# Chunks 1 to 7 of the up projection by one level of Strassen's scheme, in an fp32 recurrence and expert kernel

## The chip, the core and the metric

The kernel runs on one core of a Trainium2 chip. The metric is device time in microseconds (us) of one execution. Engines are named as in the profile: PE multiplies matrices (PEld are its weight loads), DVE, ACT and POOL work elementwise, SP issues transfers. Each engine takes its instructions in the order in which they were written; between engines there are semaphores alone.

## What is computed

Inputs and outputs are fp32. The input is 8 rows of 256 tokens with 512 channels.

```python
x = x + _L0_xattn_ref(..., _layernorm(x), ctx_2048)      # a recurrence over time, per channel
x = x + _L0_ffn_ref(_layernorm(x), gate_w, w1, b1, w2, b2)

def _L0_ffn_ref(...):                                    # E = 8 experts, D = 512, DFF = 2048
    router_logits = x @ gate_w.T
    _, sel = jax.lax.top_k(router_logits.sum(axis=0), TOP_K)      # the same 2 experts for all tokens
    rw = jax.nn.softmax(router_logits[:, sel], axis=1)
    h = jax.nn.gelu(jnp.einsum('nd,kdf->knf', x, w1s) + b1s[:, None, :])
    y = jnp.einsum('knf,kfd->knd', h, w2s) + b2s[:, None, :]
    return jnp.einsum('nk,knd->nd', rw, y)
```

The second line, over 2048 tokens and two chosen experts, is the part that the change touches. Its first product is called **up**, its second **down**.

## The kernel before

The hidden dimension of the two experts is cut into NCH = 8 **chunks** of 512 columns (four tiles f of 128), the tokens into NB = 4 **blocks** n of 512. Numbers are split: each fp32 operand is scaled and written as a high and a low half-precision part (`xh`, `xl` for the normalised tokens, `w1h`, `w1l`, `w2h`, `w2l` for a chunk's weights, `hh`, `hl` for the hidden values), and each product is the sum of three matmuls, high by high, high by low and low by high, into one bank of PSUM. A matmul streams 512 columns. So the up tile f of a block is 4 (128-channel slices) x 3 = 12 matmuls (`up_tile`, L1082), and the down tile of 128 tokens is 4 x 3 = 12 as well (`down`, L1121): 48 and 48 for a block, 384 for a chunk.

Around each up tile ACT applies the activation into `g32` (L598) and writes `hh` (L602), and DVE writes `hl` (L941). Around each down tile DVE adds the result to the output in `xa` (L970); once per block it adds the second bias (L954). Down tiles go through three banks, so that the fourth tile of a block (t = 3) waits until DVE has added the second (t = 1): the wait on `acc_done` in L1128.

For the next chunk, SP loads 1 MB of `w1` and 1 MB of `w2` into `stage1` and `stage2`; DVE takes their largest absolute values (L900, L918), PE sums a square of these over the partitions, DVE makes scales of them (L824 to L834), ACT writes the high parts (L575, L579) and DVE the low ones (L838, L844).

The order is written out by hand in `walk_chunks` (L313), the same walk for PE, ACT and DVE: up of block n + 1, then down of block n, with the next chunk's preparation at fixed places. Chunk 0 begins at `start` with weights that come in four pieces. POOL works in the stage ahead of chunk 0 only (L418, L427, L433, L439), and has no instruction in the chunks.

## Time and profile before

| | us |
|---|---|
| median of 3 runs | 800.91 (800.28 to 801.02) |
| the profiled execution, its own time | 800.26 |
| its span, first to last instruction | 798.5 |
| PE busy | 734.1 (92%) |
| DVE busy | 415.0 (52%) |
| ACT busy | 296.5 (37%) |
| POOL busy | 87.3 (11%) |

The rows that the prediction uses are in the section on rows. Matmuls overlap in the pipeline: a row gives 0.38 us for one of 512 columns, while the next one starts some 0.22 us later, so the time of a stretch of matmuls is read from starts, not from lengths. The granted clock of PE is given in tenths of full speed on the page, as a share of 2.4 GHz in the windows.

### The profile page before, as it was taken

To read this page: it belongs to the slowest core of one execution; us is meant where nothing else is said; L and a number is where in the kernel's file an instruction comes from. 1 tells how busy PE (TensorE), PEld (TensorE's weight loads), DVE (VectorE), ACT (ScalarE), POOL (GpSimd) and SP (SyncE) were. 2 spreads that over 40 slices of the span, in tenths; PEclk is the share of its full clock that TensorE was granted. 3 is DMA by queue.
4 is the path that set the end of the run, shared out by engine and by line. 5 is a ranking of instruction groups with operands and counts; after the bars stand their busy time and mean duration, and the time that the engine had idled before them with its cause. 6 is when DMAs were issued, how large, how long until landed. Compare 5 with 4: busy or idle time off the path is not lost.

```text
span 798.5 us, 10394 instructions
## 1 busy us (share of the span) xinstructions
PE 734.1 (92%) x3513; PEld 356.8 (45%) x3513; DVE 415.0 (52%) x681; ACT 296.5 (37%) x459; POOL 87.3 (11%) x83
## 2 busy tenths in 40 slices
PE   3355669999999999999999999999999999999998
PEld 2335554444444444444444444444444444444443
DVE  6999977853346334733463345434552355333333
ACT  4456664453335333422243223322343335333330
POOL 2689950000000000000000000000000000000000
PEclk9565579999999999999999999999999999999999
DMA  9200005130002000200012000300030000000112
GB/s 316 109 2 0 1 1 181 57 106 0 1 2 106 0 1 0 75 30 0 0 31 74 0 0 0 105 0 0 0 105 0 0 0 1 0 1 8 46 52 105
DMA packets 17095, 30.27 MB, mean 38 GB/s; under 512 B 800, under 2 KB 2984, under 8 KB 17072
## 3 DMA queue, kind: packets, MB, share of 16 engines
q1 hardware_dynamic: 16896, 29.89, 10.8%
q8 instruction: 13, 0.21, 0.1%
q10 hardware_dynamic: 176, 0.09, 0.0%
q14 instruction: 10, 0.08, 0.0%
HBM read 25.78 MB, written 4.19 MB: 38 GB/s over the span
## 4 chain that ended last, share of the span: by engine, by line
PE 81%; POOL 7%; DVE 6%; issue 3%; DMA 2%; ACT 0%; SPq 0%; POOLq 0%; DVEq 0%
PE ps L1132 14%; PE ps L1134 14%; PE ps L1133 14%; PE ps L1089 13%; PE ps L1091 13%; PE ps L1090 13%; POOL arena_s L433 3%; POOL arena_t L418 2%; POOL arena_y L427 1%; DMA xa<-in_x_dram 1%; DVE arena_t L661 1%; DVE arena_t L669 1%; POOL arena_y L439 1%; DVE bn L629 1%; DVE arena_v L941 1%
## 5 line engine op out<-in xcount | busy, mean ns | idle before, releaser
L598 ACT ACTIVATE arena_t<-ps,bias,gsc 128x512 f32<-128x512 f32 x128 | 99.1, 774 | 339.0 <-PE ps L1091 339.0
L941 DVE SCALAR_TENSOR_TENSOR arena_v<-arena_t,scale,arena_v 128x512 f16<-128x512 f32 x128 | 95.0, 750 | 200.8 <-ACT arena_v L602 200.7
L1132 PE MATMUL ps<-arena_y,arena_v 128*128 128x512 f16 x512 | 194.1, 379 | 1.2 <-DVE xa L970 1.1
L1133 PE MATMUL ps<-arena_y,arena_v 128*128 128x512 f16 x512 | 194.0, 379 | 0.0
L1134 PE MATMUL ps<-arena_y,arena_v 128*128 128x512 f16 x512 | 194.0, 379 | 0.0
L1091 PE MATMUL ps<-xh,arena_y 128*128 (+1 forms) x496 | 188.0, 379 | 0.0
L1090 PE MATMUL ps<-xl,arena_y 128*128 (+1 forms) x496 | 188.0, 379 | 0.0
L1089 PE MATMUL ps<-xh,arena_y 128*128 (+1 forms) x496 | 188.0, 379 | 0.0
L970 DVE SCALAR_TENSOR_TENSOR xa<-ps,rwd,xa 128x512 f32<-128x512 f32 x128 | 95.4, 750 | 145.4 <-PE ps L1134 142.7
L602 ACT ACTIVATE arena_v<-arena_t,scale 128x512 f16<-128x512 f32 x128 | 92.4, 722 | 7.5 <-DVE scale L827 1.3
L1132 PEld LDWEIGHTS ps<-arena_y,arena_v 128*128 128x128 f16 (+1 forms) x512 | 50.1, 98 | 63.3 <-DVE xa L970 3.7
L1134 PEld LDWEIGHTS ps<-arena_y,arena_v 128*128 128x128 f16 (+1 forms) x512 | 50.1, 98 | 60.5
L1133 PEld LDWEIGHTS ps<-arena_y,arena_v 128*128 128x128 f16 (+1 forms) x512 | 50.1, 98 | 59.7
L1089 PEld LDWEIGHTS ps<-xh,arena_y 128*128 128x128 f16 x496 | 49.2, 99 | 57.5
L1091 PEld LDWEIGHTS ps<-xh,arena_y 128*128 128x128 f16 x496 | 48.5, 98 | 58.5
L1090 PEld LDWEIGHTS ps<-xl,arena_y 128*128 128x128 f16 x496 | 48.5, 98 | 57.6
L575 ACT ACTIVATE arena_y<-stage,scale 128x512 f16<-128x512 f32 x32 | 20.8, 711 | 77.8 <-DVE scale L827 77.8
L1027 PE MATMUL ps<-ident,arena_s 128*128 128x128 f32 x64 | 15.0, 378 | 22.7 <-POOL arena_s L433 22.7
L1009 PE MATMUL ps<-ident,arena_v 128*128 128x128 f32 x64 | 16.4, 407 | 15.5 <-DVE arena_t L654 14.1
L433 POOL TENSOR_SCALAR arena_s<-xa,nm,rs 128x512 f32<-128x512 f32 x16 | 27.4, 1714 | 5.7 <-ACT rs L525 5.7
L418 POOL TENSOR_TENSOR arena_t<-arena_t 128x512 f32<-128x512 f32 x16 | 24.4, 1524 | 11.8 <-DVE arena_t L663 11.7
L661 DVE TENSOR_TENSOR_SCAN arena_t<-decay,arena_t 128x514 f32<-128x514 f32 x16 | 25.6, 1600 | 0.1
(129 smaller groups left out, 490.6 us busy)
## 6 DMA issues: line engine op xcount, KB each, us to landing
stage<-in_L_ffn_w_dram SPq DMA_DIRECT2D x15, 1024.0 KB, 5.1
arena_v<-in_ctx_dram SPq DMA_DIRECT2D x4, 1024.0 KB, 14.1
out_dram<-xa SPq DMA_DIRECT2D x16, 256.0 KB, 2.0
xa<-in_x_dram SPq DMA_DIRECT2D x3, 1024.0 KB, 12.2
xa<-in_x_dram SPq DMA_DIRECT2D x4, 256.0 KB, 3.8
stage<-in_L_ffn_w_dram SPq DMA_DIRECT2D x4, 256.0 KB, 3.4
arena_t<-in_L_ffn_b_dram SPq DMA_DIRECT2D x2, 256.0 KB, 6.8
b1rows<-in_L_ffn_b_dram ACTq DMA_DIRECT2D x1, 64.0 KB
```

The lines of the kernel that those rows point to most:

```text
L418: nc.gpsimd.tensor_tensor(rows_of(ek, j), rows_of(ek, j), padded(s1, j)[:, :, 0:T], ALU.add).then_inc(den_done, 1)
L433: nc.gpsimd.tensor_scalar(x2n[:, t % 2, :], xa[:, t, :], nm[:, t:t + 1], rs2[:, t:t + 1], ALU.add, ALU.mult).then_inc(x2n_ready, 1)
L598: nc.scalar.activation(g32[:, f, :], psA[f], ACT.Gelu_apprx_tanh, scale=gsc[:, par, f:f + 1], bias=bias[:, par, f:f + 1]).then_inc(g_ready, 1)
L602: nc.scalar.activation(hh[:, n, f, :], g32[:, f, :], ACT.Identity, scale=scale[:, par, HID:HID + 1]).then_inc(hh_ready, 1)
L941: nc.vector.scalar_tensor_tensor(hl[:, bass.ds(n, 1), f, :].rearrange("p a t -> p (a t)"), g32[:, f, :], scale[:, par, HID:HID + 1], hh[:, ...
L970: nc.vector.scalar_tensor_tensor(xt, psB[t], rwd[:, par, tile:tile + 1], xt, ALU.mult, ALU.add).then_inc(acc_done, 1)
L1089: nc.tensor.matmul(psA[f], a_h, tokens(xh, k), start=(k == 0), stop=False)
L1090: nc.tensor.matmul(psA[f], a_h, tokens(xl, k), start=False, stop=False)
L1091: last = nc.tensor.matmul(psA[f], a_l, tokens(xh, k), start=False, stop=(k == CT - 1))
L1132: nc.tensor.matmul(psB[t], hid_h, w2h[:, par, f, :], start=(f == 0), stop=False)
L1133: nc.tensor.matmul(psB[t], hid_h, w2l[:, par, f, :], start=False, stop=False)
L1134: last = nc.tensor.matmul(psB[t], hid_l, w2h[:, par, f, :], start=False, stop=(f == FT - 1))
```

## The change

**Up in chunks 1 to 7.** The product of a 512 x 512 weight chunk with 1024 tokens is cut in two along the columns of the chunk, the channels, and the tokens, and done with seven products instead of eight. The work comes in 28 **groups** (chunk c, token pair j, tile i), each with two up tiles on two blocks. A group's seven `product`s, six matmuls each, go into three accumulators (`psU[i]`, `psP2`, `psP3`), and four down tiles, of other blocks whose hidden values are ready, stand between them. ACT copies three partial sums out (`p1_kept`, `p5_kept`, `u2_kept`), DVE adds three pairs of sums (`c12_ready`, `c22_ready`, `c11_ready`), and then come activation, high and low part as before.

**Forms.** Three sums of weight quarters per chunk, and one quarter replaced in place, are made in fp32 by POOL (`weight_forms`), and split into high and low parts with the rest: seven parts per chunk (WP), one scale for all. Three sums of token quarters (`T1F`, `T2F`, `T4F`) and a replaced one are made once, in four units (j, k) of ten POOL instructions each (`token_forms_of`), from the parts `xh` and `xl`; ACT writes their high parts (`high_tokens`), DVE their low ones (`low_tokens`). The fp32 forms lie in four buffers that are used again by the next unit, once the low part is written (`xfl_ready`).

**Chunk 0** keeps its up tiles (`plain`), in the old order of PE, and of its down only blocks 0 and 1 are in it; blocks 2 and 3 are the first groups' down tiles. In its course stand the preparation of chunk 1 and units 0 and 1 of the token forms on ACT and DVE; units 2 and 3 are in the first two groups.

**Small things.** The scale of `xh` is 512 instead of 1024, `b2b` has its own place, the second weights' parts are written in four pieces instead of one, one small DVE step per chunk is gone, and only pairs of chunks 3 to 6 are in a loop.

On POOL, behind the stage ahead of chunk 0:

```diff
+            def token_forms_of(j, k):
...
+                t1, t3, t2, t4 = xf32
+                unit = 2 * j + k
+                base = unit * 10
+                wait(pool, xfl_ready, unit * 4 - 3)
+                nc.gpsimd.tensor_tensor(t1, b12[0], b11[0], ALU.subtract).then_inc(xf_ready, 1)
+                nc.gpsimd.tensor_tensor(xlow, b12[1], b11[1], ALU.subtract).then_inc(xf_ready, 1)
+                pool.wait_ge(xf_ready, base + 2)
+                nc.gpsimd.tensor_tensor(t1, t1, xlow, ALU.add).then_inc(xf_ready, 1)
+                wait(pool, xfl_ready, unit * 4 - 2)
...
+            pool.wait_ge(up_mm, FT)
+            weight_forms(1)
+            for j in range(2):
+                for k in range(2):
+                    token_forms_of(j, k)
+            with pool.Fori(0, NCH - 2) as i:
+                weight_forms(i + 2)
```

On ACT:

```diff
+            def high_tokens(unit):
...
+                for n, (part, high_out, _) in enumerate(token_forms(unit // 2, unit % 2)):
+                    act.wait_ge(xf_ready, unit * 10 + (3, 6, 8, 10)[n])
+                    nc.scalar.activation(high_out, part, ACT.Copy).then_inc(xfh_ready, 1)
...
+            def plain():
+                start()
+                up(0, 0, 1)
+                act.wait_ge(sc_ready, 1 + NS)
+                for n in range(WP):
+                    if n >= 3:
+                        act.wait_ge(s_ready, n - 2)
+                    high_part(1, n)
+                for f in range(FT):
+                    high_w2(1, f)
+                up(0, 0, 2)
+                high_tokens(0)
+                high_tokens(1)
+                up(0, 0, 3)
```

On DVE:

```diff
+            def low_tokens(unit):
...
+                for n, (part, high_out, low_out) in enumerate(token_forms(unit // 2, unit % 2)):
+                    dve.wait_ge(xfh_ready, unit * 4 + n + 1)
+                    nc.vector.tensor_tensor(low_out, part, high_out, ALU.subtract).then_inc(xfl_ready, 1)
...
+            def plain():
...
+                up(0, 0, 2)
+                low_tokens(0)
+                begin_down(0, 0, 1)
+                collect(0, 0, 1, 0)
+                low_tokens(1)
+                for t in range(1, GB):
+                    collect(0, 0, 1, t)
+                up(0, 0, 3)
...
+            def group(c, par, j, i, first):
...
+                collect(cd, pd, nd, 0)
+                if first and j == 0:
+                    low_tokens(2 + i)
...
+                dve.wait_ge(c12_mm, g + 1)
+                dve.wait_ge(u2_kept, g + 1)
+                nc.vector.tensor_tensor(g32[:, 2, :], psP3, g32[:, 2, :], ALU.add).then_inc(c12_ready, 1)
+                low_of(c, par, j, i, 0, 2, 0, 1)
+                collect(cd, pd, nd, 1)
+                dve.wait_ge(u3_mm, g + 1)
+                dve.wait_ge(p5_kept, g + 1)
+                nc.vector.tensor_tensor(g32[:, 1, :], psU[i], g32[:, 1, :], ALU.add).then_inc(c22_ready, 1)
```

On PE:

```diff
+            def product(bank, i, weights, tokens, fresh, done):
...
+                for k in range(CT // 2):
...
+                    nc.tensor.matmul(bank, a_h, x_h[:, k, :], start=(fresh and k == 0), stop=False,
+                                     skip_group_check=True)
+                    nc.tensor.matmul(bank, a_h, x_l[:, k, :], start=False, stop=False,
+                                     skip_group_check=True)
+                    last = nc.tensor.matmul(bank, a_l, x_h[:, k, :], start=False, stop=(k == CT // 2 - 1),
+                                            skip_group_check=True)
+                last.then_inc(done, 1)
...
+                pe.wait_ge(g_ready, NB * FT + g * 4 - 3)
+                product(psU[i], i, a(0, 0), b(0, 0), True, p1_mm)
+                pe.wait_ge(g_ready, NB * FT + g * 4)
+                wait(pe, c12_ready, g)
+                product(psP3, i, s_of(S1F), t_of(T1F), True, p5_mm)
...
+                down_tile(cd, pd, nd, 0)
+                pe.wait_ge(p1_kept, g + 1)
+                product(psU[i], i, s_of(S2F), t_of(T2F), False, u2_mm)
+                pe.wait_ge(p5_kept, g + 1)
+                product(psP3, i, s_of(S4F), b(1, 1), False, c12_mm)
+                down_tile(cd, pd, nd, 1)
+                pe.wait_ge(u2_kept, g + 1)
+                product(psU[i], i, a(1, 0), b(0, 1), False, u3_mm)
+                wait(pe, c11_ready, g)
+                product(psP2, i, a(0, 1), b(1, 0), True, c11_mm)
+                down_tile(cd, pd, nd, 2)
+                pe.wait_ge(c22_ready, g + 1)
+                product(psU[i], i, a(1, 1), t_of(T4F), False, c21_mm)
+                down_tile(cd, pd, nd, 3)
```

**DVE, in chunk 0, at the down tiles of block 1.** Before, the low parts of a block's up tiles (L941) are followed by the bias and by the four additions of down tiles (L970); the rows without a tile compute addresses and waits.

```order
L941 SCALAR_TENSOR_TENSOR arena_v<-arena_t,scale,arena_v 128x512 [waits hh_ready]
L954 ISA [waits b2_done,acc_done]
L954 SCALAR_TENSOR_TENSOR xa<-arena_t,rw,xa 128x512
L966 REGISTER_ALU
L967 REGISTER_ALU [waits down_mm]
L970 SCALAR_TENSOR_TENSOR xa<-ps,rwd,xa 128x512 [waits acc_done,b2_done]
L966 REGISTER_ALU
```

Now the same place, with lines of the changed kernel (L1112 low parts, L1125 bias, L1142 additions of down tiles, L1024 low parts of the token forms, whose inputs are the fp32 forms in `decay`).

```order
L1112 SCALAR_TENSOR_TENSOR arena_v<-arena_t,scale,arena_v 128x512 [waits hh_ready] x4
L1024 TENSOR_TENSOR arena_t<-decay,arena_t 128x512 [waits xfh_ready]
L1024 TENSOR_TENSOR xl<-decay,xh 128x512 [waits xfh_ready]
L1024 TENSOR_TENSOR arena_t<-decay,arena_t 128x512 [waits xfh_ready] x2
L1125 SCALAR_TENSOR_TENSOR xa<-b2b,rw,xa 128x512 [waits b2_done,acc_done]
L1142 SCALAR_TENSOR_TENSOR xa<-ps,rwd,xa 128x512 [waits acc_done,b2_done,down_mm]
L1024 TENSOR_TENSOR arena_t<-decay,arena_t 128x512 [waits xfh_ready]
L1024 TENSOR_TENSOR xl<-decay,xh 128x512 [waits xfh_ready]
L1024 TENSOR_TENSOR arena_t<-decay,arena_t 128x512 [waits xfh_ready] x2
L1142 SCALAR_TENSOR_TENSOR xa<-ps,rwd,xa 128x512 [waits acc_done,b2_done,down_mm] x3
```

Unit 0 of the token forms stands ahead of the bias, unit 1 between the first addition of a down tile and the other three.

**POOL, its last instructions before.** After the last normalisations (L433) its program ends.

```order
L418 TENSOR_TENSOR arena_t<-arena_t 128x512 [waits s1_ready,keys_ready]
L427 TENSOR_TENSOR arena_y<-arena_t 128x512 [waits num_done,r_ready]
L433 TENSOR_SCALAR arena_s<-xa,nm,rs 128x512 [waits x2T_ready,rs2_ready]
L427 TENSOR_TENSOR arena_y<-arena_t 128x512 [waits num_done,r_ready]
L433 TENSOR_SCALAR arena_s<-xa,nm,rs 128x512 [waits x2T_ready,rs2_ready] x6
L85 UNCONDITIONAL_BRANCH
```

Now the place where unit 0 of the token forms ends (L544 to L551) and unit 1 begins (L532).

```order
L544 TENSOR_TENSOR decay<-decay,xh 128x512 [waits xf_ready]
L546 TENSOR_TENSOR decay<-decay,xl 128x512 [waits xf_ready]
L549 TENSOR_TENSOR decay<-xh,decay 128x512 [waits xf_ready]
L551 TENSOR_TENSOR decay<-decay,xl 128x512 [waits xf_ready]
L532 TENSOR_TENSOR decay<-xh 128x512 [waits xfl_ready]
L533 TENSOR_TENSOR mask<-xl 128x512
L535 TENSOR_TENSOR decay<-decay,mask 128x512 [waits xf_ready]
L537 TENSOR_TENSOR decay<-xh 128x512 [waits xfl_ready]
L539 TENSOR_TENSOR mask<-xl 128x512 [waits xf_ready]
L541 TENSOR_TENSOR decay<-decay,mask 128x512 [waits xf_ready]
```

The first step of unit 1 waits on `xfl_ready`, which DVE raises in unit 0's low parts (L1024).

**PE, from up to down.** Before, the last matmuls of a block's up, and the first of a down tile, in the loop's first pair of chunks.

```order
L1090 MATMUL ps<-xl,arena_y 128x512
L1091 MATMUL ps<-xh,arena_y 128x512
L1124 REGISTER_ALU
L1128 ISA [waits hl_ready,w2l_ready]
L1132 MATMUL ps<-arena_y,arena_v 128x512 [waits acc_done]
L1133 MATMUL ps<-arena_y,arena_v 128x512
L1134 MATMUL ps<-arena_y,arena_v 128x512
```

Now, in a group of chunk 1, the second half of the product that goes onto `psU[i]` (weights `wfh`, `wfl`, tokens in `arena_t`) and the first half of the next one.

```order
L1412 MATMUL ps<-arena_t,wfh 128x512
L1414 MATMUL ps<-arena_t,wfh 128x512
L1416 MATMUL ps<-arena_t,wfl 128x512
L1412 MATMUL ps<-xh,wfh 128x512 [waits p5_kept]
L1414 MATMUL ps<-xl,wfh 128x512
L1416 MATMUL ps<-xh,wfl 128x512
```

A product has six matmuls, and a wait of PE stands ahead of each product and each down tile, where it stood ahead of every twelve matmuls.

## Rows read from the trace of the kernel before

**Rows 1.** The page: span, busy times, fortieths of the span, granted clock.

```profile
span 798.5 us, 10394 instructions
PE 734.1 (92%) x3513; PEld 356.8 (45%) x3513; DVE 415.0 (52%) x681; ACT 296.5 (37%) x459; POOL 87.3 (11%) x83
PE   3355669999999999999999999999999999999998
PEclk9565579999999999999999999999999999999999
```

**Rows 2.** Windows: stretch, its length, busy us (instructions) by engine, clock, DMA.

```profile
300.00:400.00 100.00, 99.96 (x466) 45.31 (x465) 44.78 (x64) 32.61 (x43) 0.00 (x0) 1.00 0.06 21
```

**Rows 3.** Timeline of PE: start, length, line; one up, a down's start, the end.

```profile
161.63 0.38 PE L1089 MATMUL ps<-xh,arena_y 128*128 x1
...
171.77 0.38 PE L1091 MATMUL ps<-xh,arena_y 128*128 x1
171.98 0.38 PE L1132 MATMUL ps<-arena_y,arena_v 128*128 128x512 f16 x1
...
794.68 0.38 PE L1134 MATMUL ps<-arena_y,arena_v 128*128 128x512 f16 x1
```

**Rows 4.** Timeline of PE at chunk 0's first down; idle time and releaser in brackets.

```profile
157.39 0.38 PE L1134 MATMUL ps<-arena_y,arena_v 128*128 128x512 f16 x1
158.89 0.39 PE L1132 MATMUL ps<-arena_y,arena_v 128*128 128x512 f16 x1 [1.12 <-DVE xa L970]
```

**Rows 5.** Timeline of DVE in chunk 0.

```profile
145.03 2.35 DVE L844 SCALAR_TENSOR_TENSOR arena_y<-stage,scale,arena_y 128x2048 f16<-128x2048 f32 x1 [2.08 <-ACT arena_y L579]
...
150.76 2.74 DVE L941 SCALAR_TENSOR_TENSOR arena_v<-arena_t,scale,arena_v 128x512 f16<-128x512 f32 x4
...
157.42 2.07 DVE L970 SCALAR_TENSOR_TENSOR xa<-ps,rwd,xa 128x512 f32<-128x512 f32 x3
...
163.66 2.08 DVE L838 SCALAR_TENSOR_TENSOR arena_y<-stage,scale,arena_y 128x512 f16<-128x512 f32 x3 [0.52 <-ACT arena_y L575]
```

**Rows 6.** Timeline of ACT in chunk 0.

```profile
150.93 0.72 ACT L602 ACTIVATE arena_v<-arena_t,scale 128x512 f16<-128x512 f32 x1
162.91 2.56 ACT L575 ACTIVATE arena_y<-stage,scale 128x512 f16<-128x512 f32 x4 [11.26 <-DVE scale L827]
...
167.27 0.76 ACT L598 ACTIVATE arena_t<-ps,bias,gsc 128x512 f32<-128x512 f32 x1
...
168.76 0.76 ACT L598 ACTIVATE arena_t<-ps,bias,gsc 128x512 f32<-128x512 f32 x1
```

**Rows 7.** POOL's groups by line: count, busy, mean ns, idle before.

```profile
L427 POOL TENSOR_TENSOR arena_y<-arena_t 128x512 f32<-128x512 f32 x16 | 18.9, 1183 | 0.0
```

**Rows 8.** Timelines of DVE, then of POOL, in the stage before chunk 0.

```profile
20.36 0.72 DVE L669 SCALAR_TENSOR_TENSOR arena_t<-arena_t,ebonus 128x512 f32<-128x512 f32 x1
...
20.60 1.53 POOL L418 TENSOR_TENSOR arena_t<-arena_t 128x512 f32<-128x512 f32 x1 [2.35 <-DVE arena_t L663]
...
111.19 0.77 POOL L433 TENSOR_SCALAR arena_s<-xa,nm,rs 128x512 f32<-128x512 f32 x1 [1.52 <-ACT rs L525]
```

**Rows 9.** DVE's groups by line and form.

```profile
L970 DVE SCALAR_TENSOR_TENSOR xa<-ps,rwd,xa 128x512 f32<-128x512 f32 x128 | 95.4, 750 | 145.4 <-PE ps L1134 142.7
L941 DVE SCALAR_TENSOR_TENSOR arena_v<-arena_t,scale,arena_v 128x512 f16<-128x512 f32 x128 | 95.0, 750 | 200.8 <-ACT arena_v L602 200.7
...
L654 DVE TENSOR_TENSOR arena_t<-arena_t,ps 128x512 f32<-128x512 f32 x16 | 10.8, 676 | 0.0
```

**Rows 10.** Windows of 1 us: where the granted clock fell and rose.

```profile
120.00:121.00 1.00, 0.85 (x3) 0.68 (x4) 0.11 (x2) 0.00 (x0) 0.00 (x0) 0.50 0.00 0
...
122.00:123.00 1.00, 1.00 (x4) 0.43 (x3) 0.93 (x5) 0.00 (x0) 0.00 (x0) 0.50 0.00 0
123.00:124.00 1.00, 1.00 (x6) 0.42 (x5) 0.93 (x5) 0.12 (x1) 0.00 (x0) 0.99 0.09 27
```

**Rows 11.** The page's DMA issues: count, KB each, median us to landing.

```profile
stage<-in_L_ffn_w_dram SPq DMA_DIRECT2D x15, 1024.0 KB, 5.1
```

More of the change, by code:

```diff
@@ L50 @@
 C_MAX = 15.0
-X_SCALE = 1024.0
+X_SCALE = 512.0
 def wait(eng, sem, value):
@@ new lines, in walk_chunks, with group_of, down_of @@
+        def walk_chunks(eng, plain, chunk):
+            plain()
+            chunk(1, 1, True)
+            chunk(2, 0, False)
+            with eng.Fori(0, NCH // 2 - 2) as i:
+                chunk(2 * i + 3, 1, False)
+                chunk(2 * i + 4, 0, False)
+            chunk(NCH - 1, 1, False)
+        def group_of(c, j, i):
+            return (c - 1) * 4 + j * 2 + i
+        def down_of(c, par, j, i):
+            n = 2 * (1 - j) + i
+            return (c, par, n) if j else (c - 1, 1 - par, n)
@@ new lines, in activate_one @@
+            def activate_one(c, par, j, i, order, slot, m, half, scaled):
+                u = NB * FT + group_of(c, j, i) * 4 + order
+                f, n = 2 * m + i, 2 * j + half
+                nc.scalar.activation(g32[:, slot, :], scaled, ACT.Gelu_apprx_tanh,
+                                     scale=gsc[:, par, W1:W1 + 1], bias=bias[:, par, f:f + 1]).then_inc(g_ready, 1)
+                act.wait_ge(g_ready, u + 1)
+                act.wait_ge(down_mm, c * TILES + n * GB + GB)
+                nc.scalar.activation(hh[:, n, f, :], g32[:, slot, :], ACT.Identity,
+                                     scale=scale[:, par, HID:HID + 1]).then_inc(hh_ready, 1)
@@ L623, in _, with chunk @@
+            def chunk(c, par, first):
+                for j in range(2):
+                    for i in range(2):
+                        group(c, par, j, i, first)
+            walk_chunks(act, plain, chunk)
         @block.vector
@@ L955, in add_b2, with begin_down @@
                                                ALU.mult, ALU.add).then_inc(b2_done, 1)
-            def down(c, par, n):
+            def begin_down(c, par, n):
                 if n == 0:
@@ L974, in _, with chunk @@
+            def chunk(c, par, first):
+                for j in range(2):
+                    for i in range(2):
+                        group(c, par, j, i, first)
             dve.sem_inc(acc_done, TILES)
-            walk_chunks(dve, up, down, early_w1, early_w2, prepare, start)
+            walk_chunks(dve, plain, chunk)
+            for n in range(2, NB):
+                down(NCH - 1, 1, n)
         @block.tensor
@@ L1121, in down @@
             def down(c, par, n):
[L1123 to L1125 removed]
                 for t in range(GB):
[L1127 to L1135 removed]
+                    down_tile(c, par, n, t)
@@ new lines, in down_tile @@
+            def down_tile(c, par, n, t):
+                since = 2 if t % 2 else GB
+                pe.wait_ge(acc_done, (c + 1) * TILES + n * GB + t - since + 1)
+                for f in range(FT):
+                    hid_h = hh[:, bass.ds(n, 1), f, t * P:(t + 1) * P].rearrange("p a t -> p (a t)")
+                    hid_l = hl[:, bass.ds(n, 1), f, t * P:(t + 1) * P].rearrange("p a t -> p (a t)")
+                    nc.tensor.matmul(psB[t], hid_h, w2h[:, par, f, :], start=(f == 0), stop=False)
+                    nc.tensor.matmul(psB[t], hid_h, w2l[:, par, f, :], start=False, stop=False)
+                    last = nc.tensor.matmul(psB[t], hid_l, w2h[:, par, f, :], start=False, stop=(f == FT - 1))
+                last.then_inc(down_mm, 1)
@@ L1137, in _, with chunk @@
+            def chunk(c, par, first):
+                for j in range(2):
+                    for i in range(2):
+                        group(c, par, j, i, first)
             keep_clock(16)
             pe.sem_inc(down_mm, TILES)
-            walk_chunks(pe, up, down, nothing, nothing, prepare, start)
+            walk_chunks(pe, plain, chunk)
+            pe.wait_ge(hl_ready, NCH * NB * FT)
+            for n in range(2, NB):
+                down(NCH - 1, 1, n)
 _INS = ['x', 'ctx_2048', 'L0_xattn_time_decay', 'L0_xattn_time_first', 'L0_ffn_gate_w', 'L0_ffn_w1', 'L0_ffn_b1',
```

341 lines of the change are left out of this document (250 added, 91 removed).

## The prediction

> **What bounds the kernel now.** I read the page first, for its busy shares and slices, then the windows of the chunks, then PE's timeline at the seams. The page shows PE at nine tenths or more from the eighth of its forty slices to the last, at full clock, and no other engine near that [rows 1]. A window in the middle has PE busy for 99.96 of 100 us, with DVE at 45 and ACT at 33 [rows 2]. PE's starts tell the price of a matmul: an up of 48 begins at 161.63, and the down behind it at 171.98 [rows 3], so 10.35/48 = 0.2156 us each, seam included, although a wait stands there. The only idle time of PE that I find in the chunks is at chunk 0's first down: 157.39, next start 158.89, where 0.22 was due, so 1.28 lost to an addition by DVE (1.12 by the bracket) [rows 4]. The last matmul starts at 794.68 [rows 3] and the span ends at 798.5 [rows 1]. So whatever takes matmuls out of the chunks shortens the kernel, as long as PE stays the engine that the others follow.
>
> **What is removed.** Two up tiles on two blocks are 8 block products of 6 matmuls; now it is 7. A group has 42 + 48 = 90 matmuls in place of 96. With 28 groups 168 matmuls go: 168 x 0.2156 = **36.2 us**, all of it on PE's path. Tail and the stage ahead of chunk 0 keep their order.
>
> **The groups.** A group lasts 90 x 0.2156 = 19.4 us. In it ACT has three copies and four pairs of activation and high part. Pairs follow each other every 1.49 us [rows 6], copies take some 0.7 (the L575 row gives 0.64 a step): 8.1 us. DVE has four additions of down tiles and four low parts at 0.75, three adds with an input in PSUM at 0.68 [rows 9], and the bias: 8.8 us. The preparation comes on top, at most eight DVE steps of 0.67 [rows 5] and seven ACT steps: both fit. What matters is lateness. I walked the heaviest group (four low weight parts and four `w2` parts on DVE), from its start on PE: DVE is through the weight parts and the bias at 4.5, the first down tile is added at 5.4 to 6.2, the `w2` parts end at 8.9, the c12 add at 9.6, ACT's pair at 11.2, its low part at 11.9, the second down tile at 12.6, the c22 add at 13.3. PE asks for c22 at 15.5: 2.2 us of slack. The last activation ends at 17.9, and PE asks for it at 20.7. Each copy has a product and a down tile behind it, 3.9 us, for one step of ACT. So I cost the groups at nothing, with DVE's lead of 2 us as cover; where it is gone, the loss is what exceeds it. Landing of weights (5.1 us, [rows 11]) has a whole group. The extra waits of PE I cost at nothing too, by the seam of rows 3; the bound is below, under C.
>
> **Chunk 0, first down.** DVE took `w2`'s low part in one piece of 2.35 from 145.03 and began the next low parts at 150.76 [rows 5]. In pieces it starts when ACT's first quarter is there and ends 0.8 earlier, and one tiny step is gone. What is then late is ACT: its last high part starts at 150.93 and ends at 151.65 [rows 6], so DVE's four low parts end at 152.5 instead of 153.4, and all that follows is **0.85** earlier. PE idles 0.4 instead of 1.3.
>
> **Chunk 0, second down.** Here I expect a new stall. With 0.85 off, ACT begins chunk 1's parts at 162.07 (162.91 before) [rows 6]: seven and four steps at 0.64 end at 169.1, where before the four and the long one let the next activation begin at 167.27 [rows 6]. Four pairs of 1.45 end at 174.9, then unit 0's high parts. DVE follows: low part of the last tile until 175.7, the first low token part until 176.4. Only then may POOL write its first buffer again, since unit 1 has no other. Unit 0 itself was ready long before. PE meanwhile starts this down at 171.98 - 0.85 = 171.1 and wants its fourth tile at 171.1 + 36 x 0.2156 = 178.9. That tile needs DVE's addition of the second, and in DVE's queue that stands behind the whole of unit 1: ten POOL steps.
>
> How long is a POOL step? L427, two fp32 inputs, is 1.18 [rows 7]. No row has half-precision inputs. The lower end is a step with one input, 0.77 [rows 8], the upper one a step of two inputs beside DVE: one that starts at 20.60, while DVE's step of 0.72 (two SBUF inputs) is under way from 20.36, takes 1.53 [rows 8], that is 0.35 more. I take 1.18, since the inputs are two, plus 0.35 for each of seven DVE steps with two SBUF inputs that fall into that stretch (three low parts of unit 0, the bias, three of unit 1), plus 0.1 for each of six steps that wait on the one before: 11.8 + 2.5 + 0.6 = 14.9. From 176.5 that is 191.4; ACT's last high part until 192.2, DVE's low part until 193.1, the addition until 193.8, PE at 193.9. The stall is **15.0**. Ends: ten steps at 0.77 and 0.6 give 8.3 in place of 14.9, a stall of 8.4; all steps at 1.53 give 15.9, a stall of 16.0.
>
> After it PE will be cold. After the sparse work ahead of chunk 0 the granted clock stands at 0.50 from 120 to 123 us, though PE works, and then at 0.99 [rows 10]: 3 us at 1.2 GHz instead of 2.4, so **1.5** lost; the lower end of this cost is 0, if 15 us without work don't make it fall.
>
> Unit 2 on POOL then runs during up of block 3 and is ready when the first group asks; unit 3 begins with unit 2's first low part, 7.7 into the first group, and has until 5 us into the second, 16.8 us: enough for 14.9. In the first group DVE has four more low parts, so that c22 is ready at 14.0 of 15.5: no stall, 1.5 of cover.
>
> The SBUF side has a rule of its own. A POOL step whose time rises beside DVE, as 1.18 to 1.53 above [rows 7, 8], is what the Trainium skill, page "SBUF — State Buffer", section "Who interferes with whom", describes: a DVE instruction with two SBUF inputs shares a read port with POOL as an exclusive lock, and who comes second waits for the whole of the other. The rows agree as far as they go: 0.35 is about what was left of the 0.72 that DVE had begun. My sum counts what the rows show; the rule, taken for whole steps, adds 2.8 and gives 783.2 (B below).
>
> **Sum.** Against the profiled execution: 800.26 - 36.2 - 0.85 + 15.0 + 1.5 = 779.7. The median of the runs was 0.65 above that execution, so **780.4**.
>
> **Rivals.**
> A: POOL's steps are short, as 0.77 of a step with one input: the stall is 8.4, the kernel 774. For it: nothing else needs POOL then. Against it: every two-input row is 1.18 or more.
> B: each of the seven DVE steps holds POOL up for its whole length, 0.75 [rows 9], instead of 0.35: 7 x 0.4 = 2.8 more, 783.2. For it, the row of 1.53; against it, that DVE mostly waits for POOL there and comes second.
> C, the slow side: at each wait of PE the pipeline empties, that is, it loses the 0.38 - 0.22 = 0.16 by which a row outlasts its successor's start [rows 3]. A group has 11 seams: 28 x 11 x 0.16 = 49, giving 830. It decides from about 4.5 seams a group (20.6 of net gain, 0.73 per group, at 0.16 each). Against it: the seam at 171.98 costs nothing.
> D: hand-offs eat the slack. If the c22 add, or the activation before it, comes 2.5 us later than I walked, PE loses 0.3 per group, 28 x 0.3 = 8: 789. For it: DVE's queue is fixed and it serves two chains; against it: slack of 1.5 to 2.8 everywhere.
> That the change doesn't do what it says would show as eight products per group; the seven calls are there.
>
> **How the numbers follow.** Forecast 0.64 (776 to 784), A 0.09, B 0.10, C 0.04, D 0.13. The likeliest is 780.4. From 772 to 789 it leaves out C, the far part of D, and an A without a cold clock: about 0.15. A measurement of this kernel tells 0.2%, 1.6 us, from no change. All cases but C are faster: 0.95; slower is C, 0.04; between them 0.01.
>
> **What would show it.** Seven products per group, each line of them 392 times, starts 0.216 apart; windows of the groups with PE at 99.9 and groups of 19.4 us; a first-down stall of about 0.4. One stall of PE near 179, in front of the fourth down tile, released by DVE's addition, with POOL idle until 176.5 and then busy without a break, and a clock of 0.5 for about 3 us behind it. I am wrong if POOL's steps are far from 1.2 to 1.5, if the stall lies elsewhere or PE idles in each group, or if chunk 0's stall is absent.

## The result, and the profile after

| | us |
|---|---|
| median before, the same chip | 800.88 (800.28 to 801.02) |
| median after | 789.21 (788.44 to 791.33) |
| ratio | 0.9858 (95%: 0.9846 to 0.9871) |
| profiled execution of after, its span | 788.68, 786.9 |

The kernel is faster, by 11.7 us (1.4%) instead of the 20.5 that I forecast, and 0.2 us outside the range. The page of after answers to [rows 1]; after the five lines on the span come two groups of matmuls.

```profile
span 786.9 us, 9734 instructions
PE 702.0 (89%) x3345; PEld 340.9 (43%) x3345; DVE 518.4 (66%) x819; ACT 374.1 (48%) x604; POOL 179.3 (23%) x151
PE   3355569965799999999999999999999999999998
...
POOL 3689960545754020002000200020002000000000
PEclk9556768989799999999999999999999999999999
...
L1416 PE MATMUL ps<-xh,arena_y 128*128 128x512 f16 x168 | 63.7, 379 | 0.0
...
L1416 PE MATMUL ps<-arena_t,wfl 128*128 128x512 f16 x112 | 42.4, 379 | 0.0
```

PE has 3345 instructions, 168 fewer. In the slices PE has a new dip, from the ninth to the eleventh of forty (157 to 216 us), and the granted clock is down in the ninth and the eleventh; behind that the rows read as before. Each line of a product has 168 + 112 matmuls here, and 112 more in two smaller groups: 392, that is seven products in each of 28 groups.

PE's timeline shows where it stood still. The first two pairs are the last start ahead of a stall and the first behind it, then comes a wait in the first group of chunk 1, and the end; the brackets give idle time and releaser.

```profile
157.38 0.38 PE L1390 MATMUL ps<-arena_y,arena_v 128*128 128x512 f16 x1
165.20 0.61 PE L1388 MATMUL ps<-arena_y,arena_v 128*128 128x512 f16 x1 [7.44 <-DVE xa L1142]
...
187.75 0.38 PE L1390 MATMUL ps<-arena_y,arena_v 128*128 128x512 f16 x1
202.05 0.61 PE L1388 MATMUL ps<-arena_y,arena_v 128*128 128x512 f16 x1 [13.93 <-DVE xa L1142]
...
233.42 0.39 PE L1412 MATMUL ps<-arena_t,arena_y 128*128 128x512 f16 x1 [0.47 <-DVE arena_t L1212]
...
783.12 0.38 PE L1390 MATMUL ps<-arena_y,arena_v 128*128 128x512 f16 x1
```

The first pair answers to [rows 4], the last line to the last one of [rows 3]: the last matmul starts 11.56 us earlier than before. Three windows (the columns as in [rows 2], the clock is the third number from the end), behind the first stall, behind the second, and in the middle of the chunks:

```profile
163.00:169.00 6.00, 3.80 (x9) 1.34 (x10) 2.71 (x4) 0.00 (x0) 2.67 (x3) 0.50 0.01 3
...
202.00:206.00 4.00, 3.95 (x10) 1.47 (x11) 0.65 (x1) 0.00 (x0) 3.84 (x5) 0.50 0.00 0
300.00:400.00 100.00, 100.00 (x466) 45.56 (x465) 61.26 (x87) 46.10 (x67) 5.63 (x5) 1.00 0.06 22
```

Behind both stalls the granted clock is 0.50, that is 1.2 of 2.4 GHz; in the middle it is busy for 100.00 of 100 us. With 0.2156 us a matmul the time is accounted for as follows. "Cold" is what the starts at half clock, 0.43 apart, cost over 0.2156.

| | forecast | measured |
|---|---|---|
| matmuls removed | -36.2 | -36.2 |
| first down of chunk 0 | -0.85 | 7.60 idle instead of 1.28: +6.3 |
| cold clock behind it | 0 | +1.9 |
| second down of chunk 0 | +15.0 | +14.1 |
| cold clock behind it | +1.5 | +2.25 |
| groups | 0 | +0.6, once (233.42) |
| sum on 800.26 | 779.7 | 789.2; its own time is 788.68 |

Half a microsecond stays unassigned. So 9.0 of the 9.5 us between this forecast and the accounted sum are the first down and the cold clock there. DVE's timeline at both places answers to [rows 5]; L1112 are low parts of hidden tiles, L1086 and L1131 small steps, L1125 the bias, L1142 additions of down tiles. L1024, in a bracket further down, are low parts of token forms.

```profile
139.89 4.76 DVE L1112 SCALAR_TENSOR_TENSOR arena_v<-arena_t,scale,arena_v 128x512 f16<-128x512 f32 x4
...
150.93 1.14 DVE L1086 SCALAR_TENSOR_TENSOR q<-q,mb 128x1 f32<-128x1 f32 x1
152.00 6.52 DVE L1112 SCALAR_TENSOR_TENSOR arena_v<-arena_t,scale,arena_v 128x512 f16<-128x512 f32 x4
...
160.82 1.08 DVE L1131 TENSOR_SCALAR rwd<-rwc,descale 128x16 f32<-128x16 f32 x1
161.93 1.71 DVE L1125 SCALAR_TENSOR_TENSOR xa<-b2b,rw,xa 128x512 f32<-128x512 f32 x1
163.74 2.07 DVE L1142 SCALAR_TENSOR_TENSOR xa<-ps,rwd,xa 128x512 f32<-128x512 f32 x3
...
201.26 1.39 DVE L1142 SCALAR_TENSOR_TENSOR xa<-ps,rwd,xa 128x512 f32<-128x512 f32 x2
```

Block 0's low parts take 4.76 instead of 2.74, block 1's 6.52 instead of 2.74 [rows 5], a step of one column 1.14 instead of 0.16, the bias 1.71 instead of 0.75. The additions, with one input in PSUM, keep their 2.07 for three, but start at 163.74 instead of 157.42: 6.32 later, which is all that PE stands longer there (7.60 for 1.28). POOL at the same time, where L515 to L521 are weight forms and L532 to L551 token forms:

```profile
140.81 1.62 POOL L515 TENSOR_TENSOR arena_s<-stage 128x512 f32<-128x512 f32 x1 [23.76 <-DMA stage<-in_L_ffn_w_dram]
...
152.01 1.16 POOL L532 TENSOR_TENSOR decay<-xh 128x512 f32<-128x512 f16 x1
153.12 1.61 POOL L533 TENSOR_TENSOR mask<-xl 128x512 f32<-128x512 f16 x1
...
160.78 1.09 POOL L544 TENSOR_TENSOR decay<-decay,xh 128x512 f32<-128x512 f32 x1
...
185.04 1.54 POOL L532 TENSOR_TENSOR decay<-xh 128x512 f32<-128x512 f16 x1 [19.21 <-DVE arena_t L1024]
...
198.26 1.42 POOL L551 TENSOR_TENSOR decay<-decay,xl 128x512 f32<-128x512 f32 x1
```

Weight forms run beside block 0's low parts, unit 0 from 152.01 beside block 1's. POOL's steps are longer as well, 1.6 beside DVE against 1.1 to 1.2 alone. Unit 1 fills 185.04 to 199.68, in which the last row ends.

### The profile page after: what moved, and what is told of

The parts are those of the page before. It is cut to its first block, busy times and chain, and to the rows that moved or that the text cites. A ratio compares the mean times of both kernels' runs of the same rounds, so it can differ in the third digit from the quotient of the medians.

```text
span 786.9 us, 9734 instructions
## 1 busy us (share of the span) xinstructions
PE 702.0 (89%) x3345; PEld 340.9 (43%) x3345; DVE 518.4 (66%) x819; ACT 374.1 (48%) x604; POOL 179.3 (23%) x151
## 4 chain that ended last, share of the span: by engine, by line
PE 75%; DVE 10%; POOL 8%; ACT 3%; issue 3%; DMA 1%; SPq 0%; DVEq 0%; POOLq 0%; ACTq 0%
PE ps L1388 13%; PE ps L1389 13%; PE ps L1390 13%; PE ps L1412 10%; PE ps L1416 10%; PE ps L1414 10%; POOL arena_s L476 3%; POOL arena_t L461 2%; DVE arena_v L1112 2%; POOL arena_y L470 1%; DVE arena_t L828 1%; DVE bn L796 1%; DVE arena_t L836 1%; DMA xa<-in_x_dram 1%; POOL arena_y L482 1%
## 5 line engine op out<-in xcount | busy, mean ns | idle before, releaser
L1142 DVE SCALAR_TENSOR_TENSOR xa<-ps,rwd,xa 128x512 f32<-128x512 f32 x128 | 95.4, 748 | 73.1 <-PE ps L1390 72.3
L735 ACT ACTIVATE arena_t<-arena_t,bias,gsc 128x512 f32<-128x512 f32 x84 | 68.1, 811 | 104.4 <-DVE arena_t L1212 53.7
L1388 PEld LDWEIGHTS ps<-arena_y,arena_v 128*128 128x128 f16 x512 | 50.4, 99 | 83.9 <-DVE xa L1142 22.4
L739 ACT ACTIVATE arena_v<-arena_t,scale 128x512 f16<-128x512 f32 x112 | 81.0, 723 | 4.9
L515 POOL TENSOR_TENSOR arena_s<-stage 128x512 f32<-128x512 f32 x7 | 9.7, 1382 | 317.1 <-DMA stage<-in_L_ffn_w_dram 317.1
L1390 PEld LDWEIGHTS ps<-arena_y,arena_v 128*128 128x128 f16 x512 | 50.5, 99 | 61.4 <-issue 1.9
L1389 PEld LDWEIGHTS ps<-arena_y,arena_v 128*128 128x128 f16 x512 | 50.4, 99 | 60.9 <-issue 1.7
L1416 PE MATMUL ps<-xh,arena_y 128*128 128x512 f16 x168 | 63.7, 379 | 0.0
L1414 PE MATMUL ps<-xl,arena_y 128*128 128x512 f16 x168 | 63.7, 379 | 0.0
L1412 PE MATMUL ps<-xh,arena_y 128*128 128x512 f16 x168 | 63.6, 379 | 0.0
L752 ACT ACTIVATE arena_t<-ps 128x512 f32<-128x512 f32 x28 | 16.7, 598 | 62.4 <-PE ps L1416 62.4
L768 ACT ACTIVATE arena_t<-ps 128x512 f32<-128x512 f32 x28 | 16.7, 598 | 58.5 <-PE ps L1416 58.5
L1412 PE MATMUL ps<-arena_t,wfh 128*128 128x512 f16 x112 | 42.4, 379 | 0.0
L1414 PE MATMUL ps<-arena_t,wfh 128*128 128x512 f16 x112 | 42.4, 379 | 0.0
L1416 PE MATMUL ps<-arena_t,wfl 128*128 128x512 f16 x112 | 42.4, 379 | 0.0
L735 ACT ACTIVATE arena_t<-ps,bias,gsc 128x512 f32<-128x512 f32 x28 | 21.8, 778 | 32.0 <-PE ps L1416 32.0
L1207 DVE TENSOR_TENSOR arena_t<-ps,arena_t 128x512 f32<-128x512 f32 x28 | 19.3, 688 | 22.9 <-PE ps L1416 22.9
```

The lines of the kernel that those rows point to most:

```text
L735: nc.scalar.activation(g32[:, slot, :], scaled, ACT.Gelu_apprx_tanh, scale=gsc[:, par, W1:W1 + 1], bias=bias[:, par, f:f + 1]).then_inc(g_ ...
L739: nc.scalar.activation(hh[:, n, f, :], g32[:, slot, :], ACT.Identity, scale=scale[:, par, HID:HID + 1]).then_inc(hh_ready, 1)
L1142: nc.vector.scalar_tensor_tensor(xt, psB[t], rwd[:, par, tile:tile + 1], xt, ALU.mult, ALU.add).then_inc(acc_done, 1)
L1207: nc.vector.tensor_tensor(g32[:, 2, :], psP3, g32[:, 2, :], ALU.add).then_inc(c12_ready, 1)
L1388: nc.tensor.matmul(psB[t], hid_h, w2h[:, par, f, :], start=(f == 0), stop=False)
L1389: nc.tensor.matmul(psB[t], hid_h, w2l[:, par, f, :], start=False, stop=False)
```

## The experiments

The theory: a POOL step that reads SBUF and a DVE step with two SBUF inputs do not run at the same time, so each waits for the other, and DVE's lateness is handed on to PE by the order of DVE's queue. A first rival: the losses have to do with the new order of the instructions, not with POOL. A second: POOL slows DVE only by being busy, whatever its steps do. A third, after the first four runs: the collision holds PE back by itself, whatever DVE's order. All medians stand beside the kernel before on the same chip (800.3 to 801.0).

**POOL's steps alone, in the kernel before.** Nothing of the change is in this kernel, but for 14 POOL steps with two inputs, where the changed kernel has its forms; nobody reads what they write.

```diff
...
+            pool.wait_ge(up_mm, FT)
+            for i in range(4):
+                nc.gpsimd.tensor_tensor(place[i], xh[:, i, 0:GT], xh[:, i, GT:2 * GT], ALU.subtract).then_inc(more, 1)
+            pool.wait_ge(mx_done, FT + 3)
+            for i in range(10):
+                pool.wait_ge(more, 4 + i)
+                nc.gpsimd.tensor_tensor(place[i % 4], xh[:, i % 4, 0:GT], xl[:, i % 4, GT:2 * GT],
...
```

> The kernel before, with fourteen POOL steps added that read two SBUF inputs each (four after the first up, ten in a chain once the first weight bounds of chunk 1 are there) and write buffers nobody reads again. Theory (a POOL step that reads SBUF and a DVE step with two SBUF inputs keep each other out): the four low parts of block 1 take over 5 us instead of 2.74, PE's idle time at chunk 0's first down grows from 1.3 to 7 to 9 us, a cold clock adds about 2, the kernel comes to 807 to 810. Rival (the stall comes from the new order of ACT and DVE, POOL only happens to be there): no change, 800.9, idle 1.3.

Measured: **812.42** (811.87 to 813.03), ratio 1.0147 (1.013 to 1.0164). DVE's timeline in this run (L953 low parts of block 1, L972 and L966 a small step and the bias, L982 additions), then the first start of PE behind its stall:

```profile
156.00 5.42 DVE L953 SCALAR_TENSOR_TENSOR arena_v<-arena_t,scale,arena_v 128x512 f16<-128x512 f32 x4
...
163.87 1.09 DVE L972 TENSOR_SCALAR rwd<-rwc,descale 128x16 f32 x1
165.25 1.44 DVE L966 SCALAR_TENSOR_TENSOR xa<-arena_t,rw,xa 128x512 f32 x1 [0.30 <-DVE rwd L972]
166.82 2.07 DVE L982 SCALAR_TENSOR_TENSOR xa<-ps,rwd,xa 128x512 f32<-128x512 f32 x3
```

```profile
168.29 0.61 PE L1144 MATMUL ps<-arena_y,arena_v 128*128 128x512 f16 x1 [8.81 <-DVE xa L982]
```

The low parts take 5.42 where they took 2.74, the small step 1.09 for 0.29, the bias 1.44 for 0.75; the additions keep their time. PE stands for 8.97 us. It is the stall of the changed kernel, and 1.4 us more, with none of the change around it, so the first rival falls. The run was 2 to 5 us over what I expected: 1.3 us of waiting ahead of the first down tile was not in the sum, the stall came out at the top of its 7 to 9, and the cold clock cost 2.2 for my 2.

**POOL busy, but only writing.** The same places, with 42 fills in place of the 14 steps; nobody reads them.

```diff
...
+            for i in range(12):
+                wait(pool, more, i)
+                nc.gpsimd.memset(place[i % 4], 1.0).then_inc(more, 1)
+            pool.wait_ge(mx_done, FT + 3)
+            for i in range(30):
+                pool.wait_ge(more, 12 + i)
+                nc.gpsimd.memset(place[i % 4], 1.0).then_inc(more, 1)
```

> As the run with added POOL steps, over about the same time, but with 42 POOL fills, which write SBUF and read nothing. Theory (it is the reading that collides): DVE's four low parts of block 1 stay at 2.7 us, the first down's idle time at 1.3, the kernel at 800.9. Rival (any work of POOL, or its writes, slows DVE): idle 5 us or more, 805 to 810.

Measured: **801.47** (801.12 to 802.16), ratio 1.001 (1.0 to 1.002). DVE's timeline at the same place:

```profile
151.22 2.74 DVE L953 SCALAR_TENSOR_TENSOR arena_v<-arena_t,scale,arena_v 128x512 f16<-128x512 f32 x4
...
156.41 0.66 DVE L972 TENSOR_SCALAR rwd<-rwc,descale 128x16 f32 x1
157.37 0.75 DVE L966 SCALAR_TENSOR_TENSOR xa<-arena_t,rw,xa 128x512 f32 x1 [0.30 <-DVE rwd L972]
```

The low parts take 2.74 and the bias 0.75, as without POOL, although POOL is busy from 150.10 to 167.55. Only some steps with one tensor input are longer (0.66 for 0.29 above), and PE waits 1.95 us there for 1.28. So it is POOL's reading that collides with DVE's second input, and the second rival falls. The account by two inputs does not cover that small step: POOL's fills lengthen it to 0.66, its reading steps to 1.09. What the Trainium skill says on the page "SBUF — State Buffer", section "Who interferes with whom", agrees with the two runs: a DVE instruction with two SBUF inputs contends with a GpSimd (POOL) instruction that reads SBUF, not with one that only writes it.

**Unit 0 behind the first down.** In the changed kernel, the token forms wait for two more additions of DVE.

```diff
+            pool.wait_ge(acc_done, TILES + 2)
             for j in range(2):
                 for k in range(2):
                     token_forms_of(j, k)
```

> The changed kernel, with one wait more: POOL starts unit 0 of the token forms when DVE has made the second addition of chunk 0's first down. Theory (POOL's reads held up DVE's low parts there): the idle time at the first down falls from 7.6 to about 2.8 (the three weight forms ahead still cost 2), the cold clock behind it (1.9) goes, the second stall stays at 13 to 16: 782 to 783. Rival (unit 0 is needed early, or the stall has another cause): 789 or more.

Measured: **784.42** (784.0 to 785.33), ratio 0.9799 (0.9783 to 0.9815), 4.8 less than the changed kernel. DVE's timeline (block 1's low parts, then chunk 1's low weight parts), and PE's two stalls:

```profile
151.94 2.73 DVE L1113 SCALAR_TENSOR_TENSOR arena_v<-arena_t,scale,arena_v 128x512 f16<-128x512 f32 x4
...
165.16 3.84 DVE L1018 SCALAR_TENSOR_TENSOR arena_y<-stage,scale,arena_y 128x512 f16<-128x512 f32 x3 [0.53 <-ACT arena_y L669]
168.92 4.71 DVE L1018 SCALAR_TENSOR_TENSOR wfl<-arena_s,scale,wfh 128x512 f16<-128x512 f32 x3
```

```profile
159.60 0.39 PE L1389 MATMUL ps<-arena_y,arena_v 128*128 128x512 f16 x1 [1.88 <-DVE xa L1143]
...
197.72 0.61 PE L1389 MATMUL ps<-arena_y,arena_v 128*128 128x512 f16 x1 [17.09 <-DVE xa L1143]
```

The low parts are back at 2.73, PE stands for 2.04 instead of 7.60, and its starts behind that are 0.216 apart: no cold clock. But unit 0 now meets chunk 1's low weight parts (3 in 3.84 and 3 in 4.71 us, 2.08 each three before), and the second stall is 17.25 instead of 14.08. So 3.2 of the 7.4 us that the first down gains come back, and the time is 1.4 to 2.4 us over what I expected.

**The additions first, at the second down.** In the changed kernel, unit 1's low parts stand behind DVE's four additions instead of behind the first.

```diff
                 begin_down(0, 0, 1)
-                collect(0, 0, 1, 0)
-                low_tokens(1)
-                for t in range(1, GB):
+                for t in range(GB):
                     collect(0, 0, 1, t)
+                low_tokens(1)
                 up(0, 0, 3)
```

> The changed kernel, but DVE makes all four additions of chunk 0's second down before the low parts of unit 1 of the token forms; nothing else moves. Theory (PE waits for an addition that stands behind unit 1 in DVE's queue): the second stall falls from 14.1 to about 3.7, unit 1 is still ready before the first group asks; with the clock warm 776.6, with a cold clock 778.8. Rival (unit 1 is what PE needs anyway): the stall moves to the first group and the time stays at 788 to 789.

Measured: **781.01** (779.79 to 781.5), ratio 0.9747 (0.9731 to 0.9764). PE's first starts behind its second stall and behind a wait in chunk 1:

```profile
193.21 0.61 PE L1387 MATMUL ps<-arena_y,arena_v 128*128 128x512 f16 x1 [3.67 <-DVE xa L1142]
...
226.24 0.39 PE L1411 MATMUL ps<-arena_t,arena_y 128*128 128x512 f16 x1 [1.37 <-DVE arena_t L1211]
```

The second stall is 3.83 where 3.7 was expected; so it hung on ten POOL steps only because they stood ahead of an addition in DVE's queue. The total is 2 to 4 us worse than expected: the clock fell behind this shorter stall too (5.1 us of cold clock in all), and unit 2 now meets block 3's low parts and the first group, where PE waits 0.37 and 1.53 us, 0.64 before.

**The additions first, at the first down.** POOL's program stays; only DVE's order changes.

```diff
...
                 early_w1(1)
-                up(0, 0, 1)
-                early_w2(1)
-                down(0, 0, 0)
+                begin_down(0, 0, 0)
+                collect(0, 0, 0, 0)
+                collect(0, 0, 0, 1)
+                early_w2(1)
+                collect(0, 0, 0, 2)
+                up(0, 0, 1)
+                collect(0, 0, 0, 3)
```

> The changed kernel with one order changed, DVE's at chunk 0's first down: bias and the first two additions ahead of W2's bound and of block 1's low parts. POOL's program and all the rest stay, so DVE's low parts of block 1 still run beside unit 0 at 1.4 us or more each. The theory: the first stall (7.60 us) and its cold clock (1.87 us) go, though the collision stays. The second stall's end hangs on unit 1, which follows the low parts of block 2 behind it, so a part comes back there, as in the run with unit 0 later (3 us there): 788.7 - 9.5 + 0 to 5 = 779 to 784. The rival (the stall is the collision's own and not the order's): 787 or more.

Measured: **784.78** (784.65 to 785.04), ratio 0.9797 (0.978 to 0.9813). Block 1's low parts on DVE, then the first start of PE behind the only stall in chunk 0:

```profile
160.39 5.75 DVE L1112 SCALAR_TENSOR_TENSOR arena_v<-arena_t,scale,arena_v 128x512 f16<-128x512 f32 x4
```

```profile
198.20 0.61 PE L1392 MATMUL ps<-arena_y,arena_v 128*128 128x512 f16 x1 [19.15 <-DVE xa L1142]
```

The low parts still take 5.75 us beside unit 0, yet the first stall is gone altogether, the 1.28 of before included (PE's starts run on at 0.2156 to 178.67), because PE does not need them until its second down begins, at 171.12. The collision by itself costs PE nothing there; the third rival falls. The second stall is 19.31: PE comes there 9.1 us earlier, unit 1 begins only 3.9 us earlier (181.19), so 5.2 of the 9.5 come back, a little more than the 5 that I allowed: the time is 0.8 us over the range.

**Both orders, and the tokens earlier.** As the last run, and at the second down the additions too, with unit 0's parts ahead of chunk 1's weights. POOL's program is that of the changed kernel.

```diff
...
                 new_scales(1, 1)
+                begin_down(0, 0, 1)
+                low_tokens(0)
+                collect(0, 0, 1, 0)
+                collect(0, 0, 1, 1)
                 for n in range(WP):
                     low_part(1, 1, n)
-                for f in range(FT):
-                    low_w2(1, 1, f)
                 up(0, 0, 2)
-                low_tokens(0)
...
+                low_tokens(1)
+                collect(0, 0, 1, 2)
+                collect(0, 0, 1, 3)
                 up(0, 0, 3)
+                for f in range(FT):
+                    low_w2(1, 1, f)
```

On ACT `high_tokens(0)` stands behind `up(0, 0, 1)`.

> POOL's program is that of the changed kernel, step for step; only DVE's and ACT's orders in chunk 0 change: a down's first two additions ahead of the low parts that PE does not need yet, unit 0's high and low parts ahead of chunk 1's weights. The theory (the collision with POOL is a cost only where a slowed DVE step stands ahead of one that PE waits for): DVE's low parts beside POOL stay at 1.6 us, but both stalls go (7.60 and 14.08 us, and 1.87 and 2.25 us of cold clock behind them), 788.7 - 25.8 = 762.9, plus 0 to 3 us where chunk 1's first group waits for unit 1's low parts: 763 to 767. The rival (the collision itself holds PE back, whatever the order): the first stall stays at 5 to 8 us, with its cold clock, 771 or more.

Measured: **775.54** (774.79 to 776.02), ratio 0.9684 (0.9668 to 0.97). Both stalls of chunk 0 are gone. The 8 to 12 us over my number lie where I had not looked, at the start of chunk 1:

```profile
199.01 0.61 PE L1393 MATMUL ps<-arena_y,arena_v 128*128 128x512 f16 x1 [3.32 <-DVE arena_v L1112]
...
218.72 0.61 PE L1417 MATMUL ps<-arena_t,arena_y 128*128 128x512 f16 x1 [4.93 <-DVE arena_t L1217]
```

Block 3's low parts, in front of the first group's first down tile, met unit 2 (6.23 us for four), and so did W2's four, which this order puts behind them (6.20) and which hold up the group's additions: 3.47 and 5.09 us, and 3.7 of cold clock.

**Unit 0's first steps ahead of chunk 0.** On top of that, three of unit 0's ten steps follow the stage ahead at once.

```diff
...
+            pool.wait_ge(xl_ready, 2 * GB)
+            token_forms_of(0, 0, 0)
             pool.wait_ge(up_mm, FT)
             weight_forms(1)
+            token_forms_of(0, 0, 1)
...
```

> As the run with the changed orders, and the first three of unit 0's ten POOL steps stand behind the stage ahead (at 117 us, where DVE's steps read PSUM and one input of SBUF) instead of behind the weight forms. The theory: unit 0 is done three or four us earlier, so what is left of a wait ahead of chunk 1's first group shrinks by up to that: 762.5 to 765. The rival (POOL slows what DVE does at 117 to 121 us, on which the first weight load hangs): chunk 0 begins 1 to 3 us later and the time is that much over the other run's.

Measured: **773.58** (772.64 to 774.97), ratio 0.9669 (0.9653 to 0.9685). The first of them on POOL:

```profile
116.79 1.16 POOL L533 TENSOR_TENSOR decay<-xh 128x512 f32<-128x512 f16 x1
```

It takes 1.16, with half-precision inputs, and the three are done at 120.4; chunk 0's first matmul starts at 128.57, within 0.1 of the changed kernel's 128.47. But what was left stood in the first group, and stays: 6.30 and 0.44 us of stall there, 1.64 ahead of it. The gain is 2 us; my 762.5 to 765 had left that stall out.

**W2's low parts earlier.** DVE does them ahead of unit 1's low parts, while POOL waits.

```diff
...
                 up(0, 0, 2)
+                for f in range(FT):
+                    low_w2(1, 1, f)
                 low_tokens(1)
...
                 up(0, 0, 3)
-                for f in range(FT):
-                    low_w2(1, 1, f)
```

Two of the low weight parts also go ahead of the two additions.

> As the run with unit 0's first steps ahead, but chunk 1's four low parts of W2 stand ahead of unit 1's low parts on DVE, so that they no longer meet unit 2 on POOL (6.21 us there) in front of the first group's additions. The theory (a slowed DVE step costs what it stands in front of): the 6.3 us that PE waits in chunk 1's first group for an addition of DVE go, and the 1.9 us of cold clock behind them; the 1.6 us ahead of that group's first down tile and some tenths stay: 773.6 - 8.2 = 765.4, 764 to 768. A rival (the first group's wait is ACT's, held by unit 2's steps on POOL): 772 or more.

Measured: **769.02** (768.21 to 769.36), ratio 0.9596 (0.958 to 0.9612). DVE's W2 parts (L1016), and block 3's low parts (L1117), which still meet unit 2:

```profile
185.59 2.73 DVE L1016 SCALAR_TENSOR_TENSOR arena_y<-stage,scale,arena_y 128x512 f16<-128x512 f32 x4
...
191.96 6.22 DVE L1117 SCALAR_TENSOR_TENSOR arena_v<-arena_t,scale,arena_v 128x512 f16<-128x512 f32 x4
```

W2's parts are at 2.73 and the first group's stall is gone, as expected; the wait ahead of the group is 3.47 instead of the 1.6 that I expected, since DVE reaches block 3's low parts 2.5 us later (191.96 for 189.45). With 2.9 us of cold clock behind it the time is 1.0 over the range.

**What is left.** Block 3's first two low parts go ahead of unit 1's, the last two additions behind block 3's, and in the first two groups the token forms stand behind the third copied-out sum on ACT and behind the additions on DVE.

```diff
...
-                low_tokens(1)
-                collect(0, 0, 1, 2)
-                collect(0, 0, 1, 3)
-                up(0, 0, 3)
+                up(0, 0, 3, range(2))
+                low_tokens(1)
+                up(0, 0, 3, range(2, FT))
+                collect(0, 0, 1, 2)
+                collect(0, 0, 1, 3)
...
```

> As the run with W2's low parts early, and three orders more: block 3's first two low parts ahead of unit 1's on DVE, the last additions of chunk 0's second down behind block 3's low parts, and units 2 and 3's high and low parts behind the first two groups' kept bank and additions. The theory: what is left is 3.5 us ahead of chunk 1's first down tile and 2.9 us of cold clock; the stall falls to about 1 us, the clock stays up, and the time is 769.0 - 5 = 764, 762 to 766. The rival (a later unit 2 only moves the wait into the first two groups or to the second pair's start): 768 or more.

Measured: **765.28** (764.54 to 765.69), ratio 0.9555 (0.9539 to 0.9571). All that PE waits for behind chunk 0's start, and two windows:

```profile
194.35 0.39 PE L1401 MATMUL ps<-arena_y,arena_v 128*128 128x512 f16 x1 [0.26 <-DVE arena_v L1117]
...
208.31 0.39 PE L1425 MATMUL ps<-arena_t,arena_y 128*128 128x512 f16 x1 [0.83 <-DVE arena_t L1223]
...
228.70 0.39 PE L1425 MATMUL ps<-arena_t,arena_y 128*128 128x512 f16 x1 [0.79 <-DVE arena_t L1223]
```

```profile
160.00:180.00 20.00, 20.00 (x96) 9.21 (x95) 17.22 (x23) 14.59 (x23) 14.25 (x11) 1.00 0.00 1
...
230.00:750.00 520.00, 520.00 (x2419) 236.56 (x2418) 311.90 (x455) 245.81 (x357) 26.99 (x20) 1.00 0.07 26
```

0.41, 0.99 and 0.95 us, and no start is 0.43 apart any more. 800.26 - 36.2 - 1.28 + 2.35 = 765.1, against 764.54 of this profiled execution: with the same matmuls, forms and POOL steps as the changed kernel, nearly the whole of the 36 us arrives once almost no slowed step stands ahead of one that PE waits for. The collisions have moved and not gone: block 1's low parts are back at 3.10 us and W2's at 2.72, others are slowed in their place, and DVE is busy for 518.1 us here as against 518.4 in the changed kernel.

| | median | first down | second down | ahead of and in chunk 1 | cold |
|---|---|---|---|---|---|
| changed kernel | 789.2 | 7.60 | 14.08 | 0.64 | 4.1 |
| unit 0 later | 784.4 | 2.04 | 17.25 | 0.64 | 1.9 |
| additions first, second down | 781.0 | 7.58 | 3.83 | 1.91 | 5.1 |
| additions first, first down | 784.8 | 0 | 19.31 | 0.64 | 2.05 |
| both orders | 775.5 | 0 | 0 | 8.56 | 3.7 |
| and unit 0's first steps early | 773.6 | 0 | 0 | 8.38 | 1.9 |
| and W2's parts early | 769.0 | 0 | 0 | 3.47 | 2.9 |
| and tokens late in the groups | 765.3 | 0 | 0 | 2.35 | 0 |

## Why the prediction missed

- **What is removed** held: 168 matmuls, starts 0.2156 apart, 36.2 us.
- **Chunk 0, first down** is the step that failed. It said 0.85 us gained and PE idle for 0.4; PE stood for 7.60. I costed DVE's steps there at their lengths in the kernel before, when POOL was idle. In the sum I let DVE slow POOL, and never asked what POOL does to DVE. The trace of before answers that question, in the stage of [rows 8] (two steps of DVE, then one of POOL):

```profile
27.01 1.98 DVE L661 TENSOR_TENSOR_SCAN arena_t<-decay,arena_t 128x514 f32<-128x514 f32 x1
...
49.27 1.24 DVE L661 TENSOR_TENSOR_SCAN arena_t<-decay,arena_t 128x514 f32<-128x514 f32 x1
...
26.71 1.19 POOL L427 TENSOR_TENSOR arena_y<-arena_t 128x512 f32<-128x512 f32 x1
```

That DVE step has two SBUF inputs. It takes 1.98 us where 0.89 us of a POOL step are still to run when it starts, and 1.24 where POOL falls idle 0.15 us after its start. The DVE step of [rows 8] itself, 0.72 there, takes 1.03 further on, at 40.86, beside POOL. On POOL's side too my reading was loose: 0.48 of that DVE step was left, not about 0.35. The rule that I cited from the Trainium skill, "SBUF — State Buffer", section "Who interferes with whom", is an exclusive lock, which works both ways; with its two sides the trace of after agrees (DVE's low parts up to 1.6 instead of 0.69 us each, POOL's steps 1.6 instead of 1.1). The cost has two parts in DVE's row: 1.24 us that block 1's low parts begin later than in the kernel before, though 0.85 earlier was forecast (block 0's low parts took 2.02 more beside the weight forms), and then 3.78 in those four, 0.79 in a small step and 0.96 in the bias: 6.8, less 0.45 between small steps, is the 6.32 by which the additions are late. The run with POOL's steps in the kernel before, and the one with unit 0 later, show it.

- **The clock behind the first down** was not in the sum, because that stall was not: 1.9.
- **Chunk 0, second down** was right in place (ahead of the fourth tile), in its releaser (DVE's addition), in its cause (ten POOL steps, shown by the two runs that move the additions there), and near in size: 14.08 for 15.0, POOL 14.64 for 14.9. The place in time is 9 us later than forecast, by the first stall and its clock. Its cold clock was 2.25 for 1.5.
- **The groups** at nothing: 27 of 28 have no stall. In the first one, where I had left 1.5 of cover, DVE's c22 addition came 0.64 late; the low token parts stand ahead of it there, beside POOL.
- **Rivals.** A fell: a step is 1.1 to 1.2 alone, 1.6 beside DVE. B gave 2.8 more for unit 1, and unit 1 took less than I had summed: wrong in its place, but its lock is what the first down was missing, on DVE's side. C fell with the seams, at 100.00 of 100 us. D, a loss in every group, fell: 0.64 once.
- **The range** reached to 789 by D, for a reason that did not occur: that the time came out so near its end is luck. What a slowed DVE costs ahead of a down tile was in no rival.

## What to carry to other kernels

Work that is given to an idle engine is not free for its neighbour: list for the stretch where it will run which DVE steps have two SBUF inputs, cost these at the length beside a reading POOL step, and follow the lateness to what stands behind them in DVE's queue. Then order that queue by what the bound engine asks for next; here this, with three POOL steps moved, was worth 24 us, while DVE's busy time stayed the same. A stall taken away at one seam comes back in part at the next one (3.2 of 7.4, 5.2 of 9.5) as long as a slower chain sets the second, so cost a mend to the end of the chain.
